# A two-layer graph kernel: node sums and gates in two groups, the weighted sum of the experts shared by TensorE and VectorE, and a shorter last block of keys

**Profiler page.** One profiled execution on the slowest core, in us unless ns is written; L12 is line 12 of the kernel. 1 busy time (PEld: TensorE's weight loads), 2 busy tenths in 40 slices (PEclk: granted clock), 3 DMA queues, 4 the chain that ended last, 5 costly groups with the idle time before them and its releaser, 6 DMA issues.

```text
span 3829.9 us, 49664 instructions
## 1 busy us (share of the span) xinstructions
PE 2486.5 (65%) x8325; PEld 1518.3 (40%) x8325; DVE 2100.5 (55%) x5722; ACT 1210.4 (32%) x3766; POOL 2734.8 (71%) x2767
## 2 busy tenths in 40 slices
PE   3767777676667767666766668767656767666620
PEld 2434444444444444444444435434333434333310
DVE  8767777776666667666667653322222222323139
ACT  4354444444333343433434313222122222212210
POOL 3467777777777777777777767777777777777740
PEclk8888888888888787888788878988888889888865
DMA  4133333344444444444444443222222222222227
GB/s 157 44 100 106 107 105 107 104 110 111 111 112 113 112 110 112 112 111 112 111 113 112 123 117 80 49 45 43 39 43 39 47 41 49 39 43 43 39 81 269
DMA packets 183665, 346.90 MB, mean 91 GB/s; under 512 B 50188, under 2 KB 116037, under 8 KB 183472
## 3 DMA queue, kind: packets, MB, share of 16 engines
q0 software_dynamic: 111232, 238.27, 26.5%
q1 hardware_dynamic: 70976, 105.31, 7.7%
q10 hardware_dynamic: 1264, 1.11, 0.1%
HBM read 284.26 MB, written 60.26 MB: 90 GB/s over the span
## 4 chain that ended last, share of the span: by engine, by line
POOL 46%; DMA 22%; issue 19%; DVE 4%; SPq 4%; PE 2%; ACT 1%; DVEq 0%; POOLq 0%; ACTq 0%
POOL big L664 27%; DMA gathered<-h_d,big 22%; POOL gathered L649 19%; SPq L495 4%; POOL big L678 1%; PE ps L898 1%; DVE big L1623 1%; ACT junk L710 1%; DVE big L1091 1%; PE ps L977 0%; DVE big L1092 0%; DVE big L1081 0%; DVE big L1082 0%; PE ps L887 0%; DVE stats L1239 0%
## 5 line engine op out<-in xcount | busy, mean ns | idle before, releaser
L649 POOL DMA_INDIRECT gathered<-h_d,big x1564 | 1579.4, 1010 | 488.3 <-issue 322.9
L977 PE MATMUL ps<-gathered,mid 128*128 x3512 | 1316.9, 514 | 613.1 <-SPq L492 397.6
L664 POOL DMA_INDIRECT big<-tab_d,big x1080 | 1028.1, 952 | 329.1 <-issue 329.1
L977 PEld LDWEIGHTS ps<-gathered,mid 128*128 128x128 f32 x3512 | 747.2, 235 | 994.4 <-issue 857.5
L1015 PE MATMUL ps<-late,weights 128*128 128x512 f32 (+1 forms) x832 | 410.3, 644 | 399.2 <-ACT gathered L833 391.3
L1361 DVE TENSOR_TENSOR big<-big,ps 128x280 f32 x878 | 388.4, 442 | 511.4 <-PE ps L977 496.4
L790 ACT ACTIVATE oh_hi<-digit_axis,big 128x64 bf16<-128x64 f32 x1024 | 349.3, 341 | 667.2 <-PE ps L983 666.1
L1477 DVE COPY big<-edge_idx 128x30 int32 x33 | 6.3, 190 | 795.0 <-DMA big<-tab_d,big 795.0
L1338 DVE SCALAR_TENSOR_TENSOR mid<-ps,big,step_rows 128x256 f32<-128x256 f32 x878 | 415.0, 473 | 8.8 <-ACT step_rows L785 0.5
L1024 PE MATMUL ps<-weights,gathered 128*128 128x256 f32 x1568 | 390.8, 392 | 39.1 <-ACT gathered L833 39.1
L1015 PEld LDWEIGHTS ps<-late,weights 128*128 128x128 f32 x832 | 166.4, 215 | 619.4 <-ACT gathered L833 421.7
(11 more groups left out here) (289 smaller groups left out, 1896.2 us busy)
## 6 DMA issues: line engine op xcount, KB each, us to landing
gathered<-h_d,big POOLq DMA_INDIRECT x1564, 2.8
y_d<-mid SPq DMA_DIRECT2D x48, 512.0 KB, 2.8
big<-tab_d,big POOLq DMA_INDIRECT x1080, 2.4
weights<-y_d SPq DMA_DIRECT2D x16, 1024.0 KB, 8.2
sums_d<-big SPq DMA_DIRECT2D x36, 360.0 KB, 2.4
gathered<-y_d SPq DMA_DIRECT2D x8, 1024.0 KB, 8.4
h_d<-gathered SPq DMA_DIRECT2D x25, 280.0 KB, 2.2
xT_d<-gathered SPq DMA_DIRECT2D x25, 256.0 KB, 2.1
```

The lines of the kernel that those rows point to most:

```text
L649: nc.gpsimd.indirect_dma_start(gathered[:, n % RING, t, :], None, h_d[:, :], bass.IndirectOffsetOnAxis(ap=tile_cols[c][:, at:at + 1], axis ...
L664: nc.gpsimd.indirect_dma_start(edge_ring[:, g, q, :], None, tab_d[:, :], bass.IndirectOffsetOnAxis(ap=gat_slot[:, g, q:q + 1], axis=0)).th ...
L977: last = nc.tensor.matmul(ps_step[k % PRING], onehot[:, k % RING, t, :], flat[:, bass.ds(slot + t * DX, DX)], start=(t == 0), stop=(t == W ...
```

**Timings so far.**

| what | value |
|---|---|
| time, median of 3 runs (lowest to highest) | 3830.95 us (3829.47 to 3833.56) |
| profiled execution: its own time / its span | 3831.67 us / 3829.9 us |
| busy: PE, DVE, ACT, POOL | 2486.5 (65%), 2100.5 (55%), 1210.4 (32%), 2734.8 (71%) us |
| chain that ended last: L664 (key columns), L678 (node sums), L1623 (weighted sum) | 27%, 1%, 1% |
| L664, gather of one column of keys, x1080 | 952 ns each |
| L791, ACT, 128x128 written and read, x1024 | 387 ns each |
| L1361, DVE, 128x280 with one operand in PSUM, x878 | 442 ns each |
| L1623 loads of `y_d`, 1024 KB each | 24 pairs, 8.2 us and 8.4 us from issue to landing |

**Reference program.**

```python
x = x + gnn(layernorm(x), stack([src, dst]), gnn_W, gnn_b)       # 6250 x 256, 200000 edges
x = x + ffn(layernorm(x), ...)                                   # 131072 edges + one self loop per node
# ffn: a graph attention router gives 16 sums per node (4 heads x 4 experts)
alpha = softmax over the edges of one dst of leaky_relu(a_src[src] + a_dst[dst])
agg = segment_sum(h[src] * alpha, dst) + b_gat
scores = layernorm(agg, ln_gamma, ln_beta).mean over the heads   # 4 per node
w = softmax(the 2 highest scores)
out = 0
for ei in range(4):
    g = w where expert ei was chosen, else 0                     # the gate
    hh = gelu(x @ W1[ei] + b1[ei])
    out = out + g[..., None] * (hh @ W2[ei] + b2[ei])
```

**Patch.** The last block of keys has 23 columns in place of 30, so that 1073 columns are gathered. The node sums are gathered in two groups, tiles 0 to 15 and tiles 16 to 48, with a semaphore each, and the gates are worked out for one group after the other. ACT writes, for some tiles, four diagonal matrices with the gates of the four experts, and PE multiplies them with the experts' outputs and adds the four up in PSUM; DVE then adds one product to `x`. This is done for all of tiles 0 to 15 (12 of them are added before the gates of the second group, 4 after) and for every second tile of the rest; DVE does the others as before, tile 48 included. The ring has 8 slots in place of 6 (`mid` and a part of `late` are added), and the loops of this stage are written out.

```diff
-    TG = GW * GG * NCH
+    TG = (E2 + P * MARKS) // P
+    LAST_W = TG - GW * (GG * NCH - 1)
+    NODE_PARTS = (0, 16, NB)
...
-                    + [flat[:, q * PAIR:(q + 1) * PAIR] for q in range(RING * WIN * D // PAIR)])
+                    + [flat[:, q * PAIR:(q + 1) * PAIR] for q in range(RING * WIN * D // PAIR)]
+                    + [mid[:, :], late[:, 0:PAIR]])
+        EARLY_TILES = NODE_PARTS[1]
+        QUADS = (PAIRS - FR) // 2
+        PE_TILES = list(range(EARLY_TILES)) + [EARLY_TILES + 2 * q + 1 for q in range(PAIRS - FR)]
+        DIAGS = 4
+        HELD = 4
+        quad_steps = lambda quad: EARLY_TILES + 10 * (quad + 1) + (EXP if quad == QUADS - 1 else 0)
+        evicted_at = lambda m: m + 1 if m < EARLY_TILES else quad_steps((m - EARLY_TILES) // 2) - 1 + (m - EARLY_TILES) % 2
...
             def store_final(q):
-                sp.wait_ge(fin_step, 2 * EXP * (q + 1))
+                sp.wait_ge(fin_step, 2 * (q + 1) if q < FR else quad_steps((q - FR) // 2))
...
+            for q in range(FR):
+                load_final(q, q)
+            for q in range(PAIRS):
+                store_final(q)
+                if q + FR < PAIRS:
+                    load_final(q + FR, q % FR)
...
-            with pool.Fori(1, NCH) as i:
+            with pool.Fori(1, NCH - 1) as i:
                 for g in range(GG):
-                    gather_block(i, g, False)
+                    gather_block(i, g, GW, False)
+            for g in range(GG):
+                gather_block(NCH - 1, g, block_width(NCH - 1, g), False)
...
-            for n in range(NB):
-                nc.gpsimd.indirect_dma_start(
-                    nsum[:, n, :], None, sums_d[:, :],
-                    bass.IndirectOffsetOnAxis(ap=end_idx[:, n:n + 1], axis=0)).then_inc(node_sums_in, 16)
+            for m in range(2):
+                for n in range(NODE_PARTS[m], NODE_PARTS[m + 1]):
+                    nc.gpsimd.indirect_dma_start(
+                        nsum[:, n, :], None, sums_d[:, :],
+                        bass.IndirectOffsetOnAxis(ap=end_idx[:, n:n + 1], axis=0)).then_inc(node_sums_in[m], 16)
...
# ACT, after the three activations of gates(m)
+                act.wait_ge(gates_ready, m + 1)
+                for k in (range(EARLY_TILES), range(EARLY_TILES, len(PE_TILES)))[m]:
+                    if k >= DIAGS:
+                        act.wait_ge(fin_mul, k - DIAGS + 1)
+                    for e in range(EXP):
+                        last = nc.scalar.activation(diags[:, k % DIAGS, e, :], ident[:, :], ACT.Copy, scale=gate[:, e, PE_TILES[k]:PE_TILES[k] + 1])
+                    last.then_inc(diag_ready, 1)
# PE
+            pe.wait_ge(gates_ready, 1)
+            for k, n in enumerate(PE_TILES):
+                q, t = divmod(n, 2)
+                pe.wait_ge(fin_in[q % FR], 16 * (q // FR + 1))
+                pe.wait_ge(diag_ready, k + 1)
+                if k >= HELD:
+                    pe.wait_ge(fin_step, evicted_at(k - HELD))
+                for e in range(EXP):
+                    last = nc.tensor.matmul(bank(k % HELD)[:, 0:D], diags[:, k % DIAGS, e, :], fin_slot[q % FR][:, t, e, :],
+                                            start=(e == 0), stop=(e == EXP - 1))
+                last.then_inc(fin_mul, 1)
# DVE: gates(m) holds the instructions of the gates before, each on the nodes of group m
+            def add_product(k):
+                x1 = nodes3[:, PE_TILES[k], 0:D]
+                dve.wait_ge(fin_mul, k + 1)
+                V.tensor_tensor(x1, x1, bank(k % HELD)[:, 0:D], ALU.add).then_inc(fin_step, 1)
...
+            gates(0)
+            dve.sem_inc(gates_ready, 1)
+            for k in range(EARLY_TILES - HELD):
+                add_product(k)
+            gates(1)
+            dve.sem_inc(gates_ready, 1)
+            for k in range(EARLY_TILES - HELD, EARLY_TILES):
+                add_product(k)
+            for quad in range(QUADS):
...
+                first = EARLY_TILES + 4 * quad
+                for n in (first, first + 2):
+                    dve.wait_ge(fin_in[n // 2 % FR], 16 * (n // 2 // FR + 1))
+                for e in range(EXP):
+                    for n in (first, first + 2):
+                        if e:
+                            dve.wait_ge(fin_step, steps_taken[0] - 1)
+                        weigh(n, e, P)
+                for k in range(EARLY_TILES + 2 * quad, EARLY_TILES + 2 * quad + 2):
+                    add_product(k)
```

More of the change, by code:

```diff
@@ L127, in gnn_ffn_kernel @@
     HCOLS = E2_W
-    TG = GW * GG * NCH
+    TG = (E2 + P * MARKS) // P
+    LAST_W = TG - GW * (GG * NCH - 1)
+    block_width = lambda i, g: LAST_W if i == NCH - 1 and g == GG - 1 else GW
+    assert (E2 + P * MARKS) % P == 0 and 0 < LAST_W <= GW
     BLOCK_WAITS = 9
+    NODE_PARTS = (0, 16, NB)
     NS = FEAT + HEADS
@@ L568, in store_final @@
             def store_final(q):
-                sp.wait_ge(fin_step, 2 * EXP * (q + 1))
[L570 to L581, removed]
+                sp.wait_ge(fin_step, 2 * (q + 1) if q < FR else quad_steps((q - FR) // 2))
+                sp.dma_start(out[q * 2 * P:(q + 1) * 2 * P, :].rearrange("(t p) c -> p t c", p=P),
+                             nodes3[:, 2 * q:2 * q + 2, 0:D]).then_inc(fin_out, 16)
+            for q in range(FR):
[4 more added lines that the diff above has]
+                    load_final(q + FR, q % FR)
+                if q == PAIRS - FR:
                     sp.dma_start(fin_slot[0][0:TAIL, 0, :, :], y_d[(NB - 1) * P:N, :, :]).then_inc(fin_in[0], 16)
-            sp.wait_ge(fin_step, (2 * PAIRS + 1) * EXP)
             sp.dma_start(out[(NB - 1) * P:N, :], nodes[0:TAIL, (NB - 1) * NX:(NB - 1) * NX + D]).then_inc(fin_out, 16)
@@ L656, in _, with gather_block @@
                 head_row, None, tab_d[:, :], bass.IndirectOffsetOnAxis(ap=head_i[:, 0:1], axis=0)).then_inc(head_in, 16)
-            def gather_block(i, g, first):
+            def gather_block(i, g, width, first):
                 pool.wait_ge(slot_ready, GG * i + g + 2)
@@ L662, in gather_block @@
                 pool.sem_inc(gathers_begun, 1)
-                for q in range(GW):
+                for q in range(width):
                     nc.gpsimd.indirect_dma_start(
@@ L848, in _ @@
             nc.scalar.activation(run_e[:, :, :], run_e[:, :, :], ACT.Exp).then_inc(run_exp, 1)
[L849 to L854, removed]
+            for m in range(2):
+                part = slice(NODE_PARTS[m], NODE_PARTS[m + 1])
+                act.wait_ge(share_expo, m + 1)
+                nc.scalar.activation(shares[:, :, part, :], shares[:, :, part, :], ACT.Exp).then_inc(share_exp, 1)
+                act.wait_ge(rvar_ready, m + 1)
+                nc.scalar.activation(nv[1][:, part], nv[1][:, part], ACT.Sqrt).then_inc(rstd_in, 1)
+                act.wait_ge(d_ready, m + 1)
+                nc.scalar.activation(nv[13][:, part], nv[12][:, part], ACT.Exp).then_inc(dexp_ready, 1)
+                act.wait_ge(gates_ready, m + 1)
[5 more added lines that the diff above has]
+                    last.then_inc(diag_ready, 1)
         @block.tensor
@@ L1460, in _, with router_block @@
             done(V.tensor_copy(carry_dst, head_row[:, FEAT + HEADS:ROW]))
-            over_heads = lambda a: a.unsqueeze(2).to_broadcast([P, GW, HEADS])
-            def router_block(i, g, more):
+            def router_block(i, g, more, width=GW):
                 k = i * GG + g
+                over_heads = lambda a: a.unsqueeze(2).to_broadcast([P, width, HEADS])
+                first, reset, going = b_first[:, 0:width], b_reset[:, 0:width], b_in[:, 0:width]
+                scores, exps, kept = e_blk[:, 0:width, :], expo[:, 0:width, :], keep[:, 0:width, :]
                 waits = [0]
@@ L1479, in router_block @@
-                V.tensor_scalar(b_reset, starts[:, bass.ds(k * GW, GW)], NEG, None, ALU.mult)
-                after(V.tensor_copy(b_in, inside[:, bass.ds(k * GW, GW)]))
-                after(V.tensor_tensor(rows[:, :, FEAT + HEADS:ROW], rows[:, :, FEAT + HEADS:ROW], over_heads(b_first), ALU.mult))
+                V.tensor_copy(first, starts[:, bass.ds(k * GW, width)])
+                V.tensor_scalar(reset, starts[:, bass.ds(k * GW, width)], NEG, None, ALU.mult)
+                after(V.tensor_copy(going, inside[:, bass.ds(k * GW, width)]))
@@ L1483, in router_block @@
+                after(V.tensor_tensor(rows[:, :, FEAT + HEADS:ROW], rows[:, :, FEAT + HEADS:ROW], over_heads(first), ALU.mult))
                 for h in range(HEADS):
-                    last = V.tensor_tensor_scan(e_blk[:, :, h], b_in, rows[:, :, FEAT + HEADS + h], carry_dst[:, h:h + 1], ALU.mult, ALU.add)
+                    last = V.tensor_tensor_scan(scores[:, :, h], going, rows[:, :, FEAT + HEADS + h], carry_dst[:, h:h + 1], ALU.mult, ALU.add)
                 after(last)
-                after(V.tensor_copy(carry_dst, e_blk[:, GW - 1, :]))
@@ L1488, in router_block @@
```

(170 more changed lines are left out.)

51 lines of the change are left out of this document (16 added, 35 removed).

**After the run.** Run time went down by 0.86%.

| | before | after |
|---|---|---|
| time, median (lowest to highest), 4 runs each | 3830.21 us (3828.81 to 3833.56) | 3797.83 us (3793.98 to 3800.59) |
| ratio after / before, 95% interval | | 0.9914 [0.9902, 0.9927] |
| span of the profiled execution | 3829.9 us | 3796.9 us |

The kernel became 32.4 us faster, where 51 us were forecast. The base differs between chips by some 5 us, so the experiments are compared by their ratio to the kernel before on the same chip, and in the traces from the first gather of node sums on.

A forecast was written before the change was run, and what follows sets the result against it. Engines taking turns, then transfers, were to bound the kernel: node sums from about 3643 us, second gates ending at 3735, 33 us of transfers and about 10 us to the end give span 3779, time 3780 us, range 3764 to 3802.

The forecast's parts named there:

- Seven columns fewer: POOL's gathering of key columns: ends 7 x 1.24 = 8.7 us sooner, and the shorter last block saves DVE another 1 us.
- First gates, twelve early products, second gates: Between the gathers and the last stage: first gates to 3686 us, twelve tiles to 3710, second gates to 3735.
- ACT's diagonals: Early tiles on PE: ACT writes four diagonals a tile, 4 x 0.39 = 1.5 us, as one possible pace.
- its allowance for a slower clock: Early tiles: PE takes 1.0 us a tile, twice that at half clock; twelve tiles put at about 23 us.
- The last stage: After the second gates end at 3735 us: 36 us of DVE work, but transfers become the limit; span ends at 3779.
- the loads of ten pairs: Last stage: ten pairs loaded with ten stores between, 10 x 1.31 MB at 395 GB/s, 33 us before the last quad.
- 10 us follow: End of the kernel, after the transfers: last quad, stores and the end of the program add about 10 us.
- The strongest way to be slower: PE at half clock, 6 us a tile: second gates held up 50 us, quads past 90, about 3890 us; slower 0.02.

**Why the prediction had the direction right and the size too large.**

- **The main cause of the gain is the work that now lies under the gathering of node sums.** With the first group's gates made to wait for all sums, and nothing else changed, the kernel took 3833.52 us against 3830.87 before: the gain was gone. From the first node sum to the end of the program it took 190.5 us, where the change takes 154.8 and the kernel before 177.1. In the trace of the change DVE starts the first gates at 3667.3 us, where before it stood idle for 40.5 us until 3715.7. Splitting the gates has a price: the two parts take 19.4 and 25.6 us, where the one took 31.2.
- **Seven columns fewer: right.** Forecast were 8.7 us of gathers and 1 us of scans. The first node sum came 10.7 us sooner in the trace. With 30 columns put back in the last block the kernel lost 8 us (0.9935 of the time of the kernel before on the same chip, 0.9914 for the change; the intervals overlap), and its first node sum came 8.5 to 11.9 us later than in three kernels with 23 columns on that chip. A slip without weight: the 49 gathers of node sums are 1.26 us apart in the trace of before, 60.5 us over 48, and not 1.24.
- **First gates, twelve early products, second gates: right to 2 us, with one term wrong.** The forecast put the end of the second gates at 3735 us; it was 3737.1. It took 1.0 us of PE for a tile and let ACT's diagonals pace it at 1.5. The trace lists two matmul instructions for one product, so a tile is 8 of them, and a tile took 1.73 us at a granted clock of 1.00 (2.4 GHz); ACT needed 1.28 us. The first tile, at 0.50 (1.2 GHz) after an idle stretch, kept DVE waiting 5.3 us, 1.5 of them before PE had its diagonals. So PE set the pace and not ACT. Twelve tiles at 1.5 us are 18 us, and the rest of the forecast's 23 us was its allowance for a slower clock; twelve at 1.73 us and some 4 us for the slow first one make the measured 24.8.
- **The last stage: the step that failed.** From the end of the second gates to the end of the program 44 us were forecast and 59.8 measured, 15.8 of the 18 us that the span missed. The forecast let the loads of ten pairs set the start of the last four tiles, 33 us on, and 10 us follow. Two things were left out of the 33 us; the remaining 1 us lies in what follows, 12 us.
  - *Tile 48's own load, 8.8 us in this trace.* The last pair was there at 3776.1 us, but DVE does tile 48 first, and its load landed at 3784.9, 18.3 us after its issue; DVE stood idle for 11.3 us. It has 106 rows and was moved by 2 of the 16 DMA engines (while it was the only transfer the DMA share was 0.12, at 49 GB/s). With all 128 rows loaded, more bytes in the same place of the queue, it landed after 11.7 us, the wait fell to 4.3 us, and the stretch behind the first node sum was 6.7 us shorter. By the time against the kernel before (0.9899 and 0.9914, overlapping intervals) the two can't be told apart, but the waits in the traces can: in two more runs with 106 rows the load landed 16.6 and 16.7 us after its issue, 6.8 and 6.9 us behind the last pair, and with 128 rows 1.9 us behind it. The shape of this load thus costs 5 to 7 us. The Trainium skill, page "DMA: Bandwidth & Descriptors", section "Why a DMA increments its semaphore by 16 and not by 1", says that a transfer is spread over the largest number of engines up to 16 that divides the slowest dimension of both its sides. By that rule 106 rows go over 2 engines and 128 over 16; the trace agrees, with the share of 0.12. Before the change the same load was hidden: DVE, at 3.2 us a pair, had no wait for it.
  - *The pairs' loads, 6 us.* They took 39 us in place of 33. The first quad ran while PE was at 0.59 of its clock, DVE waited 2.1 us for a product, and slots of the ring came free late: 287 GB/s in these 6.5 us, where 395 had been taken for the whole stretch; after it the average was 375. An estimate from these rates: 0.9 us passed before the 6.5 us began, the slow start cost 1.8, the lower rate after it 1.6, and 13.7 MB moved where 13.1 had been reckoned cost 1.4. No run tried it.
- **What TensorE's part is worth.** With DVE doing all tiles the kernel was 12.6 us slower (0.9947 of the kernel before, where the change has 0.9914), but most of that, 8.5 us in the trace, was GpSimd held up by DVE's unbroken run of operations: one gather took 15.15 us. With a wait behind each early operation the loss shrank to 3.9 us by the trace (5.7 by the ratio, 0.9929, whose interval overlaps that of the change). The early products on TensorE thus won no time by speed, 24.8 us for twelve tiles against 25.3 us of DVE with the waits and 19.2 without; they left DVE free enough for GpSimd's gathers to run on. In the last stage TensorE's part saved 5.4 us as the change stands, and 12.7 us (46.32 against 59.06) with the load of tile 48 over all engines. No run put the ring back to 6 slots, so what its two more slots are worth isn't shown.
- **The strongest way to be slower** was PE at half clock for the whole sum, 6 us a tile, for 3890 us. (The forecast let 16 early tiles hold up the second gates; in the change 12 stand before them.) PE was at half clock only for the first products of each burst: 0.50 from 3688 to 3692 us and 1.00 from 3692 to 3711.

**What to carry to other kernels.**

Work that needs only a part of a gather's results can start under the rest of it; here it was worth 35.7 us, more than the change gained in all. What is hidden in this way may be slow as long as it ends before the rest of the gather lands; here it ended an estimated 5.6 us after (last gather at 3703.5 us, 2.4 us to land, second gates at 3711.5). When a stage gets shorter, look again at every transfer that was hidden behind it, the odd-sized last one first: how many engines carry it, and whether the order of the work waits for it before pieces that are ready (tile 48 taken last wasn't tried here). The transfers' own sum is a floor only when the slots come free in time, so the ring's first releases after a wait belong in the sum.

**What the runs showed of the hardware that was not expected.**

- Back-to-back operations of VectorE with two inputs in SBUF kept GpSimd from finishing an indirect gather: 15.15 us in place of 0.94, until the run of operations ended, and 15.13 in a second kernel with the same run. It did not catch every gather: the two before took 1.22 and 1.27 us under the same run. With a short gap behind each operation (0.53 in place of 0.40 us from one to the next) no gather beside them took over 1.13 us. The Trainium skill, page "SBUF — State Buffer", section "Who interferes with whom", says that a VectorE instruction with two SBUF inputs contends with a GpSimd instruction that reads SBUF. Of VectorE's 2-port modes the same section says that whoever issues first has the shared ports for the whole instruction. The trace agrees with the contention, but the wait lasted not for one instruction of 0.40 us but for the rest of the run, some 36 of them. That the ports are the reason no run here shows; the runs show that the gaps end the wait.
- Loading 22 rows more made a load faster: 128 rows landed 11.7 us after the issue, 106 rows 16.6 to 18.3 us in three traces, in the same place of the queue.
